# Top-k attention: the turned maximum joined to the second key product, scores kept for three units, two copies on ScalarE

### What does this kernel compute?

```python
q, k, v = heads(conv(x, Wq, bq)), heads(conv(x, Wk, bk)), heads(conv(x, Wv, bv))
scores = einsum('bhnd,bhmd->bhnm', q, k) * 64 ** -0.5
kth = top_k(scores, 128)[0][..., -1:]
masked = where(scores >= kth, scores, finfo.min)
o = einsum('bhnm,bhmd->bhnd', softmax(masked, -1), v)
o = conv(o, Wo, bo) + x
h1 = relu(batchnorm(conv(o, W1, b1)))          # 512 -> 2048 channels
return batchnorm(conv(h1, W2, b2)) + o
```

### Which lines change?

The second turned product used all 128 rows, the low queries twice against high and low keys. Now it uses 66 rows: the low queries against a copy of the high keys (`keys_one`), and two further rows, the high and low part of the negated maximum, against rows of ones. The separate product with `ones` is gone, and with it the product of the two low parts. The maxima are turned tile by tile to partitions 0 and 1. The scores' ring has three units instead of four. In VectorE's window the masks alternate with the first three copies, TensorE computes the scores at other places of its window, ScalarE counts in another order, and the copies of the output and of the shift run on ScalarE.

```diff
-SCORES_AFTER = (2, 5, 6, 8)
+KEPT_RING = 3
+SCORES_HERE = {0: 3, 1: 4, 2: 5}
+MAXIMA_AT = 4
+SCORES_NEXT = {5: 0, 7: 1, 8: 2}
...
+        keys_one = sb("keys_one", [D + 2, 2, N], F32R)
-        scores = sb("scores", [P, SLOTS, N])
+        scores = sb("scores", [P, KEPT_RING * UNIT, N])
...
             # GpSimd window
-                if there(k, turn):
-                    move_threshold(k, 0, turn)
...
                 if there(k, turn):
                     move_threshold(k, 1, turn)
+                if there(k + 1, turn):
+                    move_threshold(k + 1, 0, turn)
...
             # TensorE, turned_scores
-                    for part in range(2):
-                        nc.tensor.matmul(out[:, 0:UQ], keys[:, head, chunk], q_cols[:, u % 2, part], start=part == 0, stop=False)
+                    nc.tensor.matmul(out[:, 0:UQ], keys[:, head, chunk], q_cols[:, u % 2, 0], start=True, stop=False)
...
-                    last = nc.tensor.matmul(out[:, 0:UQ], ones[:], shift[:, u % 2], start=False, stop=True)
+                    last = nc.tensor.matmul(out[:, 0:UQ], keys_one[:, head, chunk], q_cols[0:D + 2, u % 2, 1], start=False, stop=True)
...
             # TensorE window
-                if next_unit:
-                    score(k + 1, 4, turn)
                 for p in range(CHUNK_PAIRS):
-                    if p == 1:
-                        if next_unit:
-                            score(k + 1, 5, turn)
...
                     if there(k - 2, turn):
                         turned_scores(k - 2, p, turn)
                         if p >= 1:
                             weighted(k - 2, p - 1, turn)
-                    if p in SCORES_AFTER and after:
-                        score(k + 2, SCORES_AFTER.index(p), turn)
+                    if p in SCORES_HERE and there(k + 1, turn):
+                        score(k + 1, SCORES_HERE[p], turn)
+                    if p == MAXIMA_AT:
+                        turn_maxima(k - 1, turn)
+                    if p in SCORES_NEXT and there(k + 2, turn):
+                        score(k + 2, SCORES_NEXT[p], turn)
...
             # ScalarE window
-                tiles = [(u, r, j) for u, r in ((k, 0), (k - 1, 2), (k, 1)) for j in range(UNIT)]
-                for p, (u, r, j) in enumerate(tiles):
+                tiles = [(u, r, j) for u, r in ((k, 1), (k + 1, 0), (k, 2)) for j in range(UNIT)]
+                for i, (u, r, j) in enumerate(tiles):
                     if there(u, turn):
                         count_tile(u, r, j, turn)
-                    if there(k - 3, turn):
-                        exp_pair(k - 3, p, turn)
+                    if i == 0 and there(k - 3, turn):
+                        exp_pair(k - 3, CHUNK_PAIRS - 1, turn)
+                    if i == 1 and there(k - 3, turn):
+                        move_out(k - 3, turn)
+                    if i > 0 and there(k - 2, turn):
+                        exp_pair(k - 2, i - 1, turn)
+                    if i == 2 * UNIT and there(k - 1, turn):
+                        make_shift(k - 1, turn)
...
             # VectorE window
-                if new:
-                    keep_half(k + 1, 0, turn)
                 if mid:
                     lower(k - 1, 0, turn)
-                if new:
-                    keep_half(k + 1, 1, turn)
-                if mid:
                     largest(0)
-                if new:
-                    keep_half(k + 1, 2, turn)
                 if old:
                     settle(k - 2, turn)
-                    for j in range(UNIT):
+                for j in range(UNIT):
+                    if old:
                         mask(k - 2, j, turn)
-                if new:
-                    keep_half(k + 1, 3, turn)
-                if there(k - 3, turn):
-                    move_out(k - 3, turn)
+                    if new:
+                        keep_half(k + 1, j, turn)
                 if mid:
                     lower(k - 1, 1, turn)
                 if new:
-                    keep_half(k + 1, 4, turn)
+                    keep_half(k + 1, 3, turn)
                 if mid:
                     largest(1)
                 if new:
+                    keep_half(k + 1, 4, turn)
+                if mid:
+                    lower(k - 1, 2, turn)
+                if new:
                     keep_half(k + 1, 5, turn)
+                    negate_maxima(k + 1, turn)
                 if mid:
-                    make_shift(k - 1, turn)
-                    lower(k - 1, 2, turn)
                     largest(2)
                     merge()
                     judge(k - 1, turn).then_inc(judged.sem, 1)
-                if new:
-                    negate_maxima(k + 1, turn)
```

More of the change, by code:

```diff
@@ L522, in attend @@
         pool_set = sem("pool_set")
-        keys_loaded = [stream(f"keys_loaded{i}", 0, 32) for i in range(2)]
+        keys_loaded = [stream(f"keys_loaded{i}", 0, 48) for i in range(2)]
         vals_loaded = [stream(f"vals_loaded{i}", 0, 16) for i in range(2)]
         rows_loaded = [stream(f"rows_loaded{i}", 0, 64) for i in range(2)]
-        cols_loaded = [stream(f"cols_loaded{i}", 0, 64) for i in range(2)]
+        cols_loaded = [stream(f"cols_loaded{i}", 0, 48) for i in range(2)]
         scored = stream("scored", 1)
@@ L609, in load_queries @@
                 cols = u % UNITS_PER_HEAD * UQ
-                for part, name in enumerate(("q_hi", "q_lo")):
-                    for copy in range(2):
+                for part, copy, name in ((0, 0, "q_hi"), (0, 1, "q_hi"), (1, 0, "q_lo"), (1, 1, "q_lo")):
+                    if buf is q_rows or part == 0 or copy == 0:
                         sp.dma_start(buf[copy * D:(copy + 1) * D, u % 2, part].bitcast(F32),
@@ L628, in window @@
                     load_queries(q_cols, cols_loaded, k - 1, turn)
+                if (k + 4) % UNITS_PER_HEAD == 0 and there(k + 4, turn):
+                    sp.wait_ge(summed.sem, upto(summed, k - 3, CHUNK_PAIRS, CHUNK_PAIRS - 1, turn))
+                    load_head((k + 4) // UNITS_PER_HEAD, turn)
                 if there(k - 3, turn):
@@ L645, in _ @@
             nc.gpsimd.memset(unit[:], 0.0).then_inc(pool_set, 1)
-            nc.gpsimd.memset(own_tile[:], 0.0).then_inc(pool_set, 1)
-            pool.wait_ge(pool_set, 2)
+            pool.wait_ge(pool_set, 1)
             nc.gpsimd.affine_select(out=unit[:], in_=unit[:], compare_op=ALU.not_equal, fill=1.0, base=0,
                                     pattern=[[-1, P]], channel_multiplier=1).then_inc(pool_set, 1)
[L651 to L654, removed]
             nc.gpsimd.memset(minus_one[:], -1.0)
-            pool.wait_ge(pool_set, 5)
+            pool.wait_ge(pool_set, 2)
             nc.gpsimd.iota(ranks[:], pattern=[[0, UNIT], [1, DEPTH]], base=0, channel_multiplier=0,
@@ L764, in turn_maxima @@
                     pe.wait_ge(neg_made.sem, upto(neg_made, u, 1, 0, turn))
-                    pe.wait_ge(shift_made.sem, upto(shift_made, u - 1, 1, 0, turn))
-                    nc.tensor.matmul(ps_s[0:2 * UNIT, 0, UQ:512], neg_max[:, u % RING].bitcast(F32), unit[:], start=True, stop=True).then_inc(neg_turned.sem, 1)
+                    pe.wait_ge(kept.sem, upto(kept, min(u + 2, UNITS - 1) if turn is None else u + 2, 2 * UNIT, 2 * UNIT - 1, turn))
+                    for j in range(UNIT):
+                        last = nc.tensor.matmul(ps_s[0:2, j, UQ:512], neg_max[:, u % RING, j].bitcast(F32), unit[:], start=True, stop=True)
+                    last.then_inc(neg_turned.sem, 1)
             def window(k, turn):
-                next_unit, after = there(k + 1, turn), there(k + 2, turn)
-                if next_unit:
-                    score(k + 1, 4, turn)
                 for p in range(CHUNK_PAIRS):
-                    if p == 1:
-                        if next_unit:
-                            score(k + 1, 5, turn)
-                        else:
-                            turn_maxima(k - 1, turn)
                     if there(k - 2, turn):
@@ L801, in count_tile @@
                     wait_apart(act)
-                slot = u % RING * UNIT + j
-                nc.scalar.activation(marks[:, slot], scores[:, slot], ACT.Sign, bias=now[:, u % RING, j, 0:1], scale=-1.0,
+                nc.scalar.activation(marks[:, u % RING * UNIT + j], scores[:, u % KEPT_RING * UNIT + j], ACT.Sign, bias=now[:, u % RING, j, 0:1], scale=-1.0,
                                      accum_out=count[:, u % RING, j:j + 1], saturate=False).then_inc(counted[r].sem, 1)
@@ L827, in _ @@
             nc.vector.memset(vals[:, :, :, D:D + 1], 1.0).then_inc(constants, 1)
[L828 to L832, removed]
+            nc.vector.memset(low[:], 1.0).then_inc(constants, 1)
+            dve.wait_ge(constants, 2)
+            for slot in range(2):
+                nc.vector.tensor_copy(keys_one[D:D + 2, slot], low[D:D + 2]).then_inc(constants, 1)
+            dve.wait_ge(pool_set, 3)
```

(20 more changed lines are left out.)

29 lines of the change are left out of this document (12 added, 17 removed).

### Where does the old version spend its time?

The page is one execution under the profiler, slowest core; times in us unless marked ns, Lnnn a source line. Parts: engine busy times, 40 slices in busy tenths (PEclk is TensorE's granted clock), DMA queues, the critical chain, the costliest instruction groups (busy, mean ns, idle before and its releaser), DMA issues. The chain is left out here.

```text
span 5037.6 us, 82707 instructions
## 1 busy us (share of the span) xinstructions
PE 4485.7 (89%) x24852; PEld 3424.1 (68%) x24852; DVE 3849.6 (76%) x7326; ACT 2933.5 (58%) x3142; POOL 1321.0 (26%) x3069
## 2 busy tenths in 40 slices
PE   8996799999979999999779799997999779998997
PEld 7883566666656666666556566665666569998997
DVE  5555899989989989999888899888999453334545
ACT  2222777777767777777667677776777224542002
POOL 0001343434323433333223243332343130000000
PEclk9996899999989999999999899999999989999998
DMA  5441101101111010111101010110100272225334
GB/s 176 157 144 45 28 25 41 44 23 43 29 34 40 28 39 27 43 40 29 35 22 40 23 43 20 47 39 21 43 26 19 81 225 85 104 106 180 94 95 169
DMA packets 259871, 321.70 MB, mean 64 GB/s; under 512 B 107216, under 2 KB 244784, under 8 KB 255216
## 3 DMA queue, kind: packets, MB, share of 16 engines
q1 hardware_dynamic: 247568, 286.83, 19.8%
q0 software_dynamic: 4832, 19.40, 1.2%
q10 hardware_dynamic: 6912, 9.44, 0.5%
HBM read 202.04 MB, written 113.54 MB: 63 GB/s over the span
## 5 line engine op out<-in xcount | busy, mean ns | idle before, releaser
L803 ACT ACTIVATE marks<-scores,now 128x2304 fp8e5<-128x2304 f32 x864 | 1909.6, 2210 | 58.8 <-DVE scores L840 41.1
L758 PE MATMUL ps_o<-probs,vals 128*65 128x384 f32 x3456 | 1254.6, 486 | 0.2 <-ACT probs L810 0.2
L810 ACT ACTIVATE probs<-ps_t 128x768 f32<-128x768 f32 x864 | 696.3, 806 | 926.9 <-PE ps_t L748 926.3
L728 PE MATMUL ps_s<-keys,q_rows 128*128 128x384 f32 x3456 | 855.7, 384 | 259.8 <-DVE scores L840 223.4
L743 PE MATMUL ps_t<-q_cols,keys 128*128 128x384 f32 x3456 | 1009.2, 373 | 0.0
L728 PEld LDWEIGHTS ps_s<-keys,q_rows 128*128 128x128 f32 x3456 | 628.4, 195 | 476.4 <-DVE scores L840 293.6
L840 DVE TENSOR_SCALAR_CACHE_REDUCE scores<-ps_s 128x1152 f32<-128x1152 f32 x576 | 776.3, 1348 | 158.3 <-PE ps_s L728 135.8
L875 DVE MAX8 segment_top<-low 128x8 f32<-128x576 f32 x1152 | 787.7, 745 | 12.9 <-DVE low L868 3.3
L868 DVE SCALAR_TENSOR_TENSOR low<-marks,scores 128x2304 f32<-128x2304 fp8e5 x288 | 732.7, 2544 | 0.7 <-ACT marks L803 0.7
L748 PE MATMUL ps_t<-shift,ones 128*128 128x384 f32 x1728 | 729.5, 422 | 0.0
L743 PEld LDWEIGHTS ps_t<-q_cols,keys 128*128 128x128 f32 x3456 | 641.7, 191 | 127.0 <-issue 73.9
(11 more groups left out here) (235 smaller groups left out, 6063.8 us busy)
## 6 DMA issues: line engine op xcount, KB each, us to landing
scratch_h<-h SPq DMA_DIRECT2D x16, 2304.0 KB, 7.6
h_raw<-scratch_h SPq DMA_DIRECT2D x192, 192.0 KB, 2.4
q_rows<-scratch_q_hi SPq DMA_DIRECT2D x192, 96.0 KB, 2.4
q_rows<-scratch_q_lo SPq DMA_DIRECT2D x192, 96.0 KB, 2.5
q_cols<-scratch_q_hi SPq DMA_DIRECT2D x192, 96.0 KB, 2.4
q_cols<-scratch_q_lo SPq DMA_DIRECT2D x192, 96.0 KB, 2.4
x_raw<-in_x POOLq DMA_DIRECT2D x12, 768.0 KB, 5.4
scratch_q_hi<-part_hi SPq DMA_DIRECT2D x48, 192.0 KB, 1.9
```

The lines of the kernel that those rows point to most:

```text
L728: last = nc.tensor.matmul(ps_s[:, c, 0:UQ], q_rows[:, u % 2, part, j * P:(j + 1) * P], keys[:, u // UNITS_PER_HEAD % 2, (h * 3 + c) * UQ:( ...
L758: last = nc.tensor.matmul(ps_o[0:D + 1, 0:UQ], vals[:, head, 2 * p + c], probs[:, (u * CHUNK_PAIRS + p) % 2, c], start=p == 0 and c == 0, ...
L803: nc.scalar.activation(marks[:, slot], scores[:, slot], ACT.Sign, bias=now[:, u % RING, j, 0:1], scale=-1.0, accum_out=count[:, u % RING, ...
L810: nc.scalar.activation(probs[:, n], ps_t[n][:, :, 0:UQ], ACT.Exp, scale=1.0 / RANGE).then_inc(exped.sem, 1)
```

### How long did it take before?

| what | value |
|---|---|
| median of 3 runs | 5041.11 us |
| the profiled execution's own time | 5039.3 us |
| its span | 5037.6 us |
| PE / PEld busy | 4485.7 us (89%) / 3424.1 us (68%) |
| VectorE (DVE) busy | 3849.6 us (76%) |
| ScalarE (ACT) busy | 2933.5 us (58%) |
| GpSimd (POOL) busy | 1321.0 us (26%) |
| `partition_all_reduce` of the verdict (L700) | x96, first at 529.3 us, last at 3947.3 us |
| exponentials (L810): idle just before | 926.9 us, 926.3 of it until TensorE's `ps_t` |
| span 2000 to 2200 us: PE / DVE / ACT busy | 186.89 / 183.85 / 152.71 us, PEclk 1.00 |

### Did it help?

Run time went up by 9.5%.

The changed kernel takes 5520.83 us (median of 4 runs, 5509.53 to 5526.75) against 5040.47 us for the kernel before in the same comparison: a ratio of 1.0951, 95% interval 1.0929 to 1.0972. It is 480 us slower. The profiled execution took 5509.53 us, its span is 5507.9 us.

The account below looks back on a forecast made before the run. The prediction took VectorE, the fuller of two engines taking turns on one score bank, to set the pace of attention's windows of about 36 us; 5,041 - 100 (copies) - 20 (score waits) = about 4,920 us, range 4,835 to 5,010.

Parts of the forecast that it names:

- The step that failed: VectorE's idle ahead of the masks, 1.1 us a window, is the branch behind the verdict and stays after the change.
- The waits for scores: VectorE's 1.2 us a window of waiting for TensorE's scores shortens by 0.2 us a window, 20 us in all.
- the wait of a score behind a chunk pair: TensorE's score 2 comes about 2.5 us after score 1; VectorE has only a 1.4 us copy and mask to fill it.
- The strongest way to a slower kernel: ScalarE's late last count delays VectorE, TensorE's clock may fall: at 2 us a window, 5,110 us; slower by over 0.2%: 0.10.
- The copies: Output copy (549 ns) and shift product (540 ns) leave VectorE for ScalarE: 1.0 us a window, about 100 us in 96 windows.
- The 120 us of gain forecast: Attention windows: about 100 us from copies taken off VectorE plus 20 us from shorter waits for scores.
- TensorE's product: One 384-column product in four per chunk goes, 1,728 at about 190 ns: some 330 us of TensorE work, mostly off the path.

### Why was the prediction wrong?

Forecast was 4,920 us with a range of 4,835 to 5,010; the kernel takes 5,521 us. The main cause of the loss: before VectorE may write the masks of a unit, it has to read a verdict that GpSimd reduces, and branch on it. VectorE's copies used to cover this, and after the change it lies open in every window. With verdict, read and branch taken off VectorE's path the changed kernel took 4883.87 us and the old one 4893.32 us, so the whole difference of 480 us hangs on them; the new order alone, put into the old kernel, made it 317 us slower in one run.

- **The step that failed** was one clause: that VectorE's 1.1 us of idle ahead of the masks "is the branch behind the verdict and stays". What it is was right: in the old kernel the verdict was there 5.1 us before VectorE ran out of work, and only the read and the branch stood open. That it stays was wrong, since it rested on the work queued in front of it. The verdict has a path of its own beside VectorE: from the sixth copy of a unit over ScalarE's count and GpSimd's threshold move (7.0 us together), 5.9 us in which GpSimd is idle, and the reduction (ended at 13.4 us), to the read and the branch (17.3 us, when nothing hides them). The old order had some 20 us of VectorE's work over it, among it three score copies of 1.35 us. The change puts those three behind the branch, and the third step-down (taking the scores just below the threshold), 2.5 us, ahead of the sixth copy. About 12.3 us of work are left, less than the 13.4 us to the verdict. So in a window without a repair VectorE waits 1.3 us (mean) until the reduction ends and then sees read and branch in full, 2.8 us (mean) where they used to start ahead of the end of its work: the idle ahead of the first mask grew from 1.1 to 3.9 us a window. I had the move of the copies before me, and asked only what it did to the waits for scores.
- **The waits for scores** were to fall by 0.2 us a window; they rose from 1.2 to 3.6 us. Part of it I had described, the wait of a score behind a chunk pair, and priced too low: without any verdict the changed kernel still waits 2.6 us a window against 2.0 in the old one. 1.0 us of the rest came with the clock. TensorE stalls for about 8 us in the open wait, the granted clock falls from 1.00 to 0.50 (2.4 to 1.2 GHz), and the first score after it takes 2.3 us instead of the usual 1.5. With 80 products a window of no use put into the stall the waits fell to 2.6 us, and the time by 98 us to 5422.48.
- **The strongest way to a slower kernel** named the clock rightly, and ScalarE's count wrongly: VectorE waited for that count 0.4 us a window, 33.1 us in all. Clock and count were given 2 us a window, and the clock was worth 1.0; the verdict was not in it at all.
- **The copies** came off VectorE as forecast, 1.1 us a window, 549 and 540 ns; ScalarE does them in 488 and 477 ns and had room. The 120 us of gain forecast do not appear even without the wait: with verdict and branch left out of both kernels the changed one is 9 us ahead.
- **TensorE's product** went. The turned products of 128 keys got 0.18 us shorter, against 0.19 forecast, some 310 us in all. That it was off the path fits with the two kernels being level without the verdict; no run puts the old product back alone.

By window, in us: +2.8 ahead of the masks, +2.3 ahead of the copies, +0.4 for counts, -1.1 for the two copies, together +4.4. The mean distance of two judgings, in which VectorE writes its verdict, from the first of the 96 to the last, grew by 5.0, from 36.0 to 41.0, and 95 such distances make 473 of the 480 us. The remaining 0.6 us I have not assigned. Nor is it split what the changed kernel loses beyond the order alone (5,521 against 5,361 us); that stays open.

Shortening the path on GpSimd did not help. With the reduction placed ahead of the next threshold move it ended 2.7 us after the judging instead of 6.9, and the idle ahead of the masks fell from 343.9 to 74.3 us, yet the kernel took 5488.27 us in its one run: ScalarE then waited 768 us for the threshold that came later. Putting one more step-down and its maxima ahead of the branch gave 5632.63 us, since it moved the sixth copy, where the path begins, later as well.

### What carries over to other kernels?

Before work is moved past a wait, find what that wait is the end of, and count the path from where it starts: behind a wait of 1 us can stand a path of 17 us that the moved work was hiding. The profile showed this one as "issue" on the waiting engine, so follow the value that is waited for, through every engine's own order, back to the instruction on your engine that starts it. Then compare the work that stays between the two, before and after the move.

### What did the runs show of the hardware?

- GpSimd sits idle for 5.9 us (median) ahead of each reduction over partitions and for 7.2 us (mean of 87 windows of the changed kernel) behind it. What fills the time ahead does not wait for the reduction's semaphore: with the reduction placed so that the idle stretch was over before the judging, it began 0.2 us after the judging.
- From the sequencer's read of the verdict to the first instruction behind the skipped repair it took 1.2 us in 32 windows and 3.6 to 4.2 us in 48 of the changed kernel. All 48 had an 8 KB packet of the instruction queue in between, none of the 32 had one. Queued work of VectorE hides only a part of this: in the kernel before the read comes about 1.3 us (median) ahead of the end of the third copy, and the idle left is 1.1 us a window.
- More work made the kernel faster: 80 products a window with no use, in TensorE's stall, took 98 us off.
